# Gather and pooling by a product with the selection as the stationary side

### What is the reference?

```python
normed = _ln(hidden_states, g1, b1)
scores = jax.nn.sigmoid(jnp.einsum('bld,d->bl', normed, Wr) + br)
k = max(1, int(round(ROUTE_FRAC * l)))
_, idx = jax.lax.top_k(-scores, k)
attn_mask = jnp.zeros((b, l), bool).at[jnp.arange(b)[:, None], idx].set(True)
q = (normed @ Wq + bq).reshape(b, l, H, dh)
kk = (normed @ Wk + bk).reshape(b, l, H, dh)
v = (normed @ Wv + bv).reshape(b, l, H, dh)
logits = jnp.einsum('blhd,bmhd->bhlm', q, kk) / jnp.sqrt(jnp.float32(dh))
probs = jax.nn.softmax(logits, axis=-1)
ctx = jnp.einsum('bhlm,bmhd->blhd', probs, v).reshape(b, l, d)
attn_out = ctx @ Wo + bo
w = scores / (jnp.sum(scores, axis=1, keepdims=True) + 1e-06)
pooled = jnp.einsum('bl,bld->bd', w, normed)
mix_out = (normed + scores[..., None] * pooled[:, None, :]) @ Wm + bm
merged = jnp.where(attn_mask[..., None], attn_out, mix_out)
h = hidden_states + merged
n2 = _ln(h, g2, b2)
ffn = jax.nn.gelu(n2 @ W1 + bf1, approximate=False) @ W2 + bf2
return h + ffn
```

### What was edited?

The two sides of the gather product change places. Before, a product has 128 features of `nh` as the stationary side and 22 columns of `Z` as the moving one, 12 products in a group. Now `Z` has 32 columns a tile (the last 10 zero) and is stationary, and 384 features of `nh` move; tile t writes the PSUM partitions 32t to 32t+31, 4 products in a group. The result has the rows on the partitions, so ScalarE copies it to SBUF and TensorE turns it in three fp32 turns into another bank, from which the same copies as before are made. One block of the feed-forward product is moved from before the turns of the softmax (`FILL[10]`, 3 to 2) to between the gather product and the three turns (`FILL[18]`, 1).

```diff
-        Z = sb("Z", [P, TILES, ZT])
+        Z = sb("Z", [P, TILES, 32])
+        rows = sb("rows", [P, D])
...
+        GT_BANK = 5
...
-        gp_all = psum[:, GP_BANK, 0:KC * TILES * ZT].rearrange("p (c t k) -> p c t k", t=TILES, k=ZT)
+        gp_all = psum[:, GT_BANK, 0:D].rearrange("p (c t k) -> p c t k", t=TILES, k=32)
...
-        FILL = [4, 2, 1, 3, 2, 1, 0, 1, 1, 2, 3, 2, 1, 0, 0, 0, 1, 0]
+        FILL = [4, 2, 1, 3, 2, 1, 0, 1, 1, 2, 2, 2, 1, 0, 0, 0, 1, 0, 1]
...
+            pl.memset(Z[:, :, :], 0.0).then_inc(s["setup_pool"], 1)
...
                 act.wait_ge(s["gp_ps"], count(g, 1, 1))
+                act.copy(rows[:, :], bank(GP_BANK, width=D)).then_inc(s["rows_set"], 1)
+                act.wait_ge(s["gt_ps"], count(g, 1, 1))
                 act.copy(pooled(pool[0], 0), gp_pooled).then_inc(s["pool_hi"], 1)
...
                 pe.wait_ge(s["z_set"], count(g, 1, 1))
-                for c in range(KC):
-                    for t in range(TILES):
-                        o = (c * TILES + t) * ZT
-                        last = pe.matmul(bank(GP_BANK)[:, o:o + ZT], nh[:, t, c * P:(c + 1) * P], Z[:, t, :],
-                                         start=True, stop=True)
+                for t in range(TILES):
+                    last = pe.matmul(psum[32 * t:32 * t + 32, GP_BANK, 0:D], Z[:, t, :], nh[:, t, :],
+                                     start=True, stop=True)
                 last.then_inc(s["gp_ps"], 1)
                 also(FFN_1 + 1)
+                fill(FILL[18])
+                pe.wait_ge(s["rows_set"], count(g, 1, 1))
+                for c in range(KC):
+                    last = pe.transpose(bank(GT_BANK)[:, c * P:(c + 1) * P], rows[:, c * P:(c + 1) * P], ident)
+                last.then_inc(s["gt_ps"], 1)
                 fill(FILL[8])
```

More of the change, by code:

```diff
@@ L254, in gnn_ffn_kernel @@
         FILL1 = [2, 2, 2, 2, 4]
-        FILL = [4, 2, 1, 3, 2, 1, 0, 1, 1, 2, 3, 2, 1, 0, 0, 0, 1, 0]
+        FILL = [4, 2, 1, 3, 2, 1, 0, 1, 1, 2, 2, 2, 1, 0, 0, 0, 1, 0, 1]
         PARAMS_IN = 16 * 17
-        POOL_SETUP = 6
+        POOL_SETUP = 7
         ROWS_IN = 16 * 5
@@ L267, in gnn_ffn_kernel @@
             x1_ready stats2 norm2 hid_ready nh_ready t2_ps nT_hi nT_lo v2_ps v2_hi v2_lo
-            k2_ps k2_hi k2_lo diag_set bc_ps z_set gp_ps y_set yt_ps YT_set
+            k2_ps k2_hi k2_lo diag_set bc_ps z_set gp_ps rows_set gt_ps y_set yt_ps YT_set
             gat_hi gat_lo pool_hi pool_lo q2_ps q2_set qB_hi qB_lo pw_ps R_lo_set R_hi s2_ps
@@ L1067, in both @@
                     dve.wait_ge(s["same_set"], 4)
+                    dve.wait_ge(s["setup_pool"], POOL_SETUP - 1)
                 for t in range(TILES):
```

### What did one profiled run look like?

The page is one execution under the profiler, slowest core; times in us unless marked ns, Lnnn a source line. Parts: engine busy times, 40 slices in busy tenths (PEclk is TensorE's granted clock), DMA queues, the critical chain, the costliest instruction groups (busy, mean ns, idle before and its releaser), DMA issues.

```text
span 1842.6 us, 46129 instructions
## 1 busy us (share of the span) xinstructions
PE 1785.5 (97%) x18257; PEld 1079.8 (59%) x18257; DVE 1110.0 (60%) x3191; ACT 919.6 (50%) x1665; POOL 727.1 (39%) x991
## 2 busy tenths in 40 slices
PE   6789999999999999999999999999999999999989
PEld 3565655656566565655656565565655656565554
DVE  6765664747656574765747556574765747466450
ACT  4546455454554546355454555545455454545533
POOL 2234344434343433443444433443444344434422
PEclk9779999999999999999999999999999999999999
DMA  5210101001010100101001010100101001010000
GB/s 177 69 39 11 39 20 35 20 14 34 16 39 20 34 10 16 39 20 34 24 11 34 16 39 20 34 15 13 36 20 36 23 11 34 16 39 19 15 14 18
DMA packets 70796, 54.03 MB, mean 29 GB/s; under 512 B 47418, under 2 KB 70548, under 8 KB 70548
## 3 DMA queue, kind: packets, MB, share of 16 engines
q1 hardware_dynamic: 70548, 50.60, 9.7%
HBM read 25.01 MB, written 12.58 MB: 20 GB/s over the span
## 4 chain that ended last, share of the span: by engine, by line
PE 86%; DVE 9%; POOL 2%; issue 2%; ACT 0%; DMA 0%; DVEq 0%; POOLq 0%; SPq 0%; ACTq 0%
PE psum L1263 47%; PE psum L1329 16%; PE psum L1555 5%; PE psum L1521 3%; PE psum L1271 2%; PE psum L1428 2%; PE psum L1453 2%; PE psum L1438 2%; PE psum L1544 2%; POOL x L562 2%; PE psum L1597 1%; DVE x L1005 1%; DVE space_u L994 1%; PE psum L1300 1%; DVE scratch L1080 1%
## 5 line engine op out<-in xcount | busy, mean ns | idle before, releaser
L508 POOL TENSOR_TENSOR hT_lo<-space_g,hT_hi 128x512 f16<-128x512 f32 x192 | 222.2, 1157 | 361.1 <-ACT hT_hi L643 361.1
L1263 PE MATMUL psum<-space_n,w_hi 128*128 128x512 f16 x1152 | 344.6, 381 | 1.6 <-DVE space_n L921 1.6
L500 POOL TENSOR_TENSOR rstd<-ve,minus_half 128x1 f32<-128x1 f32 (+1 forms) x192 | 116.8, 608 | 382.4 <-DVE neg_mean L909 380.5
L1329 PE MATMUL psum<-w_hi,hT_lo 128*128 128x384 f16 x768 | 250.8, 327 | 0.0
L1329 PE MATMUL psum<-w_hi,hT_hi 128*128 128x384 f16 x768 | 250.6, 326 | 0.0
L1329 PE MATMUL psum<-w_lo,hT_hi 128*128 128x384 f16 x768 | 250.5, 326 | 0.0
L1263 PE MATMUL psum<-space_n,w_lo 128*128 128x512 f16 x576 | 218.8, 380 | 0.0
L642 ACT ACTIVATE space_g<-psum,vecs 128x512 f32<-128x512 f32 x192 | 132.1, 688 | 170.6 <-PE psum L1263 170.2
L1263 PEld LDWEIGHTS psum<-space_n,w_hi 128*128 128x128 f16 x1152 | 107.4, 98 | 127.8 <-issue 3.7
L994 DVE TENSOR_TENSOR space_u<-psum,space_u 128x768 f16<-128x768 f32 x64 | 60.8, 951 | 157.9 <-ACT space_u L703 157.9
L985 DVE TENSOR_TENSOR space_p<-psum,mask 128x768 f32<-128x768 f32 x64 | 61.3, 958 | 126.0 <-PE psum L1428 126.0
(11 more groups left out here) (247 smaller groups left out, 4094.1 us busy)
## 6 DMA issues: line engine op xcount, KB each, us to landing
vB<-space_v SPq DMA_DIRECT2D x256, 49.5 KB, 2.0
xin<-x_dram SPq DMA_DIRECT2D x16, 768.0 KB, 4.8
out_dram<-resid SPq DMA_DIRECT2D x64, 192.0 KB, 1.9
hT_hi<-L_ffn_W_dram SPq DMA_DIRECT2D x4, 576.0 KB, 4.0
adj_in<-adj_dram SPq DMA_DIRECT2D x16, 128.0 KB, 4.6
hT_lo<-L_ffn_W_dram SPq DMA_DIRECT2D x3, 576.0 KB, 3.9
hT_hi<-L_gnn_Wv_dram SPq DMA_DIRECT2D x1, 576.0 KB, 5.9
hT_hi<-L_gnn_Wk_dram SPq DMA_DIRECT2D x1, 576.0 KB, 7.0
```

The source lines that it names most:

```text
L500: steps.done(pl.tensor_tensor(rstd[:, t, :], ve[:, t, :], minus_half[:, 0:n], ALU.pow))
L508: pl.tensor_tensor(hT[1][:, m, :], gel[m % 2][:, :], hT[0][:, m, :], ALU.subtract)\
L1263: last = pe.matmul(o, lhs(k, a), rhs(k, b), start=(n == 0), stop=(n == total_ - 1))
L1329: last = pe.matmul(bank(6 + t % 2, width=D), hT[a][:, m, t * P:(t + 1) * P], w_2[b][:, m, :], start=(n == 0), stop=(n == 3 * HC - 1))
```

### How long did it take before?

| quantity | value |
|---|---|
| median of 3 runs | 1848.0 us (1847.97 to 1849.69) |
| the profiled execution's own time | 1844.54 us |
| its span | 1842.6 us |
| TensorE busy | 1785.5 us (97%) |
| VectorE busy | 1110.0 us (60%) |
| ScalarE busy | 919.6 us (50%) |
| GpSimd busy | 727.1 us (39%) |
| share of TensorE in the chain of waits | 86% |
| ScalarE, 512 fp32 columns from PSUM to fp16 (L643), mean of one | 680 ns |

### Did it help?

Faster: a run takes 1.2% less time than it did.

The changed kernel takes 1826.1 us (median of 4, 1824.4 to 1828.0) against 1848.4 us before (median of 4); the ratio is 0.9881, 95% interval 0.9867 to 0.9895.

What follows compares the result with a forecast made beforehand. TensorE was taken to bound the kernel (busy 97% of the span). Per group, 1.6 + 0.33 + 0.5 = 2.43 us against 2.70 gains 0.27 us, 4 us in all, somewhat more with deeper overlap: 1843 us, range 1829 to 1860.

Steps and rivals of the forecast that it cites:

- the overlap of the column groups: Gather product on TensorE: only neighbouring tiles overlap, so its eight passes cost five pass times, 1.6 us a group.
- the clock: TensorE's granted clock: the prediction gave no term for it and claimed no change from it.
- What had held the old gather: Gather before the change: the 128-column fp32 weight loads, not the 22 columns, cost 112 ns a pass, 2.70 us in all.
- The case of full overlap: Gather product: all four column groups overlap fully, 0.7 us, gaining 1.2 us a group and ending at 1829 us.
- The turns and the copy: After the gather: three added turns cost about 0.33 us; ScalarE's row copy, about 0.55 us, is covered by the moved block.
- The wait at the softmax's turns: TensorE at the softmax's turns: without the moved block it comes 0.97 us sooner and waits some 0.5 us a group.

### Why was the prediction wrong?

The direction was right, the size was not: 1843 us was forecast, a gain of 4 or 5 us, and 1826.1 us came, a gain of 22 us, outside the range of 1829 to 1860 us. Two steps failed: the overlap of the column groups was counted too shallow, and the clock was put at nothing.

The main cause of the outcome is that all four column groups of TensorE work at the same time on the fp32 product. The gather takes 0.78 us a group instead of 2.70 us. With the four tiles put through the whole array instead, and all else of the change kept, it took 2.68 us and the kernel 1852.4 us, 0.35% slower than before; with the column groups it is 1.2% faster. The 28 us between the two ratios are the 1.9 us of overlap times the 16 groups, within 10%.

**What had held the old gather (right as far as it was tested).** The forecast said that the 112 ns of a pass of 22 columns were those of the 128-column fp32 weight load, and not of the columns. With the selection padded to 42 columns the gather still took 2.70 us, so it is not the columns. That it is the load is the likely reading, but no run changed the load alone.

**How deep the overlap goes (the first step that failed).** The forecast counted only neighbouring tiles as overlapping, since both passes of a tile share a column group: five pass times, 1.6 us. It took for granted that a pass that cannot start holds up those behind it. That does not fit what ran: the eight passes went as two rounds of four. With each product issued twice, sixteen passes took 1.46 us in the order 0, 0, 1, 1, 2, 2, 3, 3 and 1.43 us in the order 0, 1, 2, 3, 0, 1, 2, 3, while strict order would have needed about 4.2 us for the first. In the first of these orders the passes of a round start 12 to 18 ns apart and in the second 7 ns, as they would if the first pass of each tile went ahead of the waiting ones. This term was 0.8 us a group too large, 13 us in all. The case of full overlap was named in the forecast, with 0.7 us and 1829 us, but only as the edge of the range. Put right, this term alone moves the forecast from 1843 to about 1830 us, just inside the range; that the result lies below it needs the clock as well.

The Trainium skill bears on this in two places. "TensorEngine Tiling (Array Packing)", section Tiling Modes, says that different tiles of the array can load weights and multiply in parallel; the trace agrees (four passes running in the first 0.3 us). "TensorE: Matmul & The Clock Gate", Part 3, The mechanism, says that matmuls start and end strictly in program order, and that only loads are pulled ahead. By that rule the run with each product twice in a row would have needed some 4.2 us for the gather, by the pass time measured here; it needed 1.46 us, so the measurement decides against the rule for fp32 passes in column groups. (Only if passes of one tile could run at once would the rule survive, and the spacing of the starts speaks against that.)

**The turns and the copy (right).** Three turns were to take 0.33 us and took 0.33 us. The copy of the rows took 0.48 us on ScalarE and was hidden by the moved block, as forecast.

**The wait at the softmax's turns (right in kind, a little small).** Forecast was 0.5 us a group; from start to start the loss is 0.67 us. The forecast took VectorE's last softmax product to be done at 889.15, where the next instruction of VectorE starts; by the row it was read from it ends at 889.22 (888.46 and 0.76 us). It also left out the way from there to TensorE: in the changed kernel the turns start 0.15 us after that product's end (878.65 to 878.80). With both, TensorE would have been released at 889.37 instead of arriving at 888.71, which is 0.66 us. The profile records only 0.50 us as idle, since a recorded idle time begins at the end of the last matmul, 0.17 us after the next could have started; that it equals the forecast is chance. With only the block moved in the kernel before, the undisturbed group became 0.51 us longer, the wait less 0.16 us that the block saves where it now stands. The wait is not taken back anywhere else.

**The clock (the second step that failed: it was put at nothing).** Before, TensorE's granted clock fell from 1.00 to 0.50 (2.4 to 1.2 GHz) within 1 us of the end of the gather in three of the 14 steady groups, and each of these was 1.55 us longer: 4.6 us. In the profiled execution of the changed kernel it happens in none of them. The runs tie it to the sparse stream of short passes, rather than to the length of the gather: the whole-array version streams 384 columns a pass for the same 2.68 us and has no low stretch either, its five executions at a mean clock of 0.989 to 0.990 against 0.981 to 0.984 before. With 42 columns a pass in place of 22 the mean clock rose from 0.982 to 0.984 and the kernel took 3 us less. The kernel before with only a block moved has the low stretches in seven of the 14, each again starting within about 1 us of the gather's end. The forecast worked from one undisturbed group of the timeline and so could not see this; that the periods of the groups differ would have shown it. The passes are not the whole cause: the gather is the same in the groups that are struck and those that are not, and in the kernel before these are the second, seventh and twelfth. How a given group comes to be struck was not tested.

In numbers for a group: forecast 1.6 + 0.33 + 0.5 = 2.43 us against 2.70; measured 0.78 + 0.33 + 0.67 = 1.78 us, a little over 0.9 us saved. The traced periods give 0.82 to 0.89 us a group, 13 to 14 us over 16 groups, and with 4.6 us from the clock it agrees with the 18.7 us by which the profiled spans differ. The medians of the timed runs differ by 22 us. The profiled execution of before, 1844.5 us, was quicker than its median by 4 us, and most of that is probably the number of low stretches: in 21 later executions of the same kernel the time goes with the mean granted clock, from 1843.9 us at 0.984 to 1849.7 us at 0.980, and by their size (3.4 us at half clock, 1.55 us lost) two or three stretches more would cost these 4 us. The clocks of the executions behind the median itself are not on record.

### What carries over to other kernels?

A small product whose passes are held up by a wide fp32 weight load is worth turning round: make the narrow operand the stationary side, give each tile its own column group of 32, and count the time as rounds of passes (two for fp32); in the two orders of issue tried here the order did not matter. Count it without the column groups too: here the swap without them made the kernel 0.35% slower. A block of other work taken from one place to cover a new wait has to be charged where it is missing, from start to start and not by recorded idle time, and the periods of all groups should be laid side by side before one of them is taken as typical.

### What did the runs show of the hardware that was not expected?

- fp32 passes in four column groups run four at a time: 8 passes of 384 columns in 0.78 us, 16 in 1.43 to 1.46 us, against 0.335 us for each pass on the whole array.
- The order of issue among the groups hardly mattered: 1.46 us with two products of a tile in a row, 1.43 us in turn. The passes of a round start 12 to 18 ns apart in the first and 7 ns in the second, as if each tile's first pass were started past those that wait.
- A TensorE that the profile calls busy can lose its clock: with TensorE recorded as busy 3.56 of 3.80 us, 2.70 us of it the gather's passes of 22 columns, the granted clock went to 0.50 in the stretch after it (217.4 to 220.8). This came in 3 of 14 steady groups. A gather of 2.68 us in 384-column passes kept 1.00 in all 14.
- An fp32 pass with 128 stationary columns took 112 ns, with 22 as with 42 columns streaming through it.
